# A perceiver kernel of two layers: the weights of the scan's inputs are loaded in the first stage and prepared while x is loaded

## The diff under test

The seven loads of `scan_inputs`' weights go from ScalarE's queue in that stage to the end of SyncE's loads in the first stage (`stage_cross0`); only the load of a stays. Their tiles, w_c among them, lie in `room`, an area that is allocated for the whole kernel, and that `scan_states` uses later for three of the four state tiles and `stage_tail` for v and scaled. VectorE prepares w_c and the bias before the statistics of x instead of behind the coefficients; the clamp of a comes last.

```diff
@@ stage_cross0, sync
             sp.dma_start(g.cross_cols[:, 1:2], g.dram["L1_xattn_bk"].rearrange("(p a) -> p a", a=1)).then_inc(g.cross_in, 16)
+            load_scan_weights(sp, g)
             with sp.Fori(0, T // 2 - 1) as i:
@@
+SCAN_LOADS = 7
+ROOM = 2 * DI + 2 * TAPS * DI + DB * XW + 3 * DI + 4
...
+def load_scan_weights(sp, g):
+    w_in_T, taps, _, w_x, w_dt, b_dt, cb3, rowmask = scan_weights(g)
...
+    sp.dma_start(w_in_T, g.dram["L1_attn_W_in_T"]).then_inc(g.scan_in, 16)
+    sp.dma_start(taps.rearrange("p k e -> p (k e)"), g.dram["L1_conv_T"].to_broadcast([P, TAPS * DI])).then_inc(g.scan_in, 16)
+    sp.dma_start(w_x, g.dram["L1_attn_W_x_T"].rearrange("(c p) n -> p c n", p=P)).then_inc(g.scan_in, 16)
+    sp.dma_start(w_dt, g.dram["L1_attn_W_dt_T"].to_broadcast([P, DI])).then_inc(g.scan_in, 16)
+    sp.dma_start(b_dt, row("L1_attn_b_dt").to_broadcast([P, DI])).then_inc(g.scan_in, 16)
+    sp.dma_start(cb3, row("L1_attn_conv_b").to_broadcast([3, DI])).then_inc(g.scan_in, 16)
+    sp.dma_start(rowmask, g.dram["c_rowmask"]).then_inc(g.scan_in, 16)
@@ scan_inputs
-        W_LOADS = 8
+        W_LOADS = 1
@@ scan_inputs, scalar: the issues of the seven loads are gone
-            nc.scalar.dma_start(w_in_T[:, :], g.dram["L1_attn_W_in_T"]).then_inc(w_in, 16)
...
@@ scan_inputs, vector
-            arrived_stats(nc, g, dve, x_in, stats)
-            norm_coefficients(nc, g, None, dve, ln_step, lnw)
             vec.memset(ones[:, :], 1.0).then_inc(prep, 1)
             vec.memset(cb[:, :], 0.0).then_inc(prep, 1)
             vec.memset(half[:, :], 0.5).then_inc(prep, 1)
-            dve.wait_ge(w_in, 16 * W_LOADS)
+            dve.wait_ge(g.scan_in, 16 * SCAN_LOADS)
             for k in range(TAPS):
                 vec.tensor_tensor(w_c[:, k, :], w_in_T[:, 0:DI], taps[:, k, :], ALU.mult).then_inc(prep, 1)
-            vec.tensor_scalar(a[:, :], a[:, :], 5.0, None, ALU.min).then_inc(a_step, 1)
             dve.wait_ge(prep, 3)
             split_row(vec, dve, prep, TAPS + 3, cb3[:, :], rowmask, (c_hi[:, :], c_rest[:, :], c_f[:, :]), cb[0:3, :])
+            arrived_stats(nc, g, dve, x_in, stats)
+            norm_coefficients(nc, g, None, dve, ln_step, lnw)
+            dve.wait_ge(w_in, 16 * W_LOADS)
+            vec.tensor_scalar(a[:, :], a[:, :], 5.0, None, ALU.min).then_inc(a_step, 1)
             pipeline(dve, step, 3, 1, TAPS)
@@ scan_states
-        h = [sb(f"h{q}", [P, NH, DI]) for q in range(NQ)]
+        h = [g.room[:, q * NH * DI:(q + 1) * NH * DI].rearrange("p (m d) -> p m d", m=NH) for q in range(NQ - 1)]
+        h.append(sb(f"h{NQ - 1}", [P, NH, DI]))
@@ stage_tail
-        v = sb("v", [P, GT, DI])
+        v = g.room[:, 0:GT * DI].rearrange("p (k d) -> p k d", k=GT)
-        scaled = [sb(f"scaled{k}", [P, TOK]) for k in range(4)]
+        scaled = [g.room[:, GT * DI + k * TOK:GT * DI + (k + 1) * TOK] for k in range(4)]
@@ build
+        g.room = sb("room", [P, ROOM])
+        g.scan_in = nc.alloc_semaphore("scan_in")
```

More of the change, by code:

```diff
@@ L1 @@
+import itertools
 import numpy as np
@@ L1618, in stage_scan1, with scan_weights, row @@
         stage_tail(nc, g, uz, dt)
+SCAN_LOADS = 7
+ROOM = 2 * DI + 2 * TAPS * DI + DB * XW + 3 * DI + 4
+def scan_weights(g):
+    first = list(itertools.accumulate([0, 2 * DI, TAPS * DI, TAPS * DI, DB * XW, DI, DI, DI, 3]))
+    w_in_T, taps, w_c, w_x, w_dt, b_dt, cb3, rowmask = (g.room[:, a:b] for a, b in zip(first, first[1:]))
+    by_tap = "p (k e) -> p k e"
+    return (w_in_T, taps.rearrange(by_tap, k=TAPS), w_c.rearrange(by_tap, k=TAPS), w_x.rearrange("p (c n) -> p c n", c=DB),
+            w_dt, b_dt, cb3[0:3], rowmask[0:3])
+def load_scan_weights(sp, g):
+    w_in_T, taps, _, w_x, w_dt, b_dt, cb3, rowmask = scan_weights(g)
+    def row(name):
+        return g.dram[name].rearrange("(a n) -> a n", a=1)
+    sp.dma_start(w_in_T, g.dram["L1_attn_W_in_T"]).then_inc(g.scan_in, 16)
[5 more added lines that the diff above has]
+    sp.dma_start(rowmask, g.dram["c_rowmask"]).then_inc(g.scan_in, 16)
 def scan_inputs(nc, g, uz, dt, xd, a):
@@ L1626, in scan_inputs @@
         sb, ps = tensor_makers(nc, ctx, "si")
[L1627 to L1632, removed]
+        w_in_T, taps, w_c, w_x, w_dt, b_dt, cb3, rowmask = scan_weights(g)
+        c_rest, c_f = sb("c_rest", [3, DI]), sb("c_f", [3, DI])
         c_hi, cb = sb("c_hi", [3, DI], BF16), sb("cb", [P, DI], BF16)
-        ones, rowmask = sb("ones", [P, P], BF16), sb("rowmask", [3, 3])
+        ones = sb("ones", [P, P], BF16)
         lnw = sb("lnw", [P, 4, T])
@@ L1718, in step @@
                     nc.scalar.activation(soft[:, t - 3, :], soft[:, t - 3, :], ACT.Tanh, scale=0.5).then_inc(tanh_sb, 1)
-            nc.scalar.dma_start(w_in_T[:, :], g.dram["L1_attn_W_in_T"]).then_inc(w_in, 16)
[L1721 to L1726, removed]
             nc.scalar.dma_start(a[:, :], g.dram["L1_attn_A_log"].rearrange("(a n) -> a n", a=1).to_broadcast([P, NS])).then_inc(w_in, 16)
-            nc.scalar.dma_start(rowmask[:, :], g.dram["c_rowmask"]).then_inc(w_in, 16)
             norm_coefficients(nc, g, act, None, ln_step, lnw)
```

## What the kernel has to compute

```python
xz = jnp.einsum('bld,ed->ble', x, W_in)
xc, z = (xz[..., :d_inner], xz[..., d_inner:])
xt = jnp.swapaxes(xc, 1, 2)
conv = jax.lax.conv_general_dilated(xt, conv_w, window_strides=(1,), padding=[(conv_w.shape[-1] - 1, 0)], ...)
conv = conv + conv_b[None, :, None]
u = jax.nn.silu(jnp.swapaxes(conv, 1, 2))
x_dbl = jnp.einsum('bld,ed->ble', u, W_x)
dt_raw = x_dbl[..., :1]
dt = jnp.clip(jax.nn.softplus(jnp.einsum('blo,eo->ble', dt_raw, W_dt) + b_dt), 0.0001, 10.0)
A = -jnp.exp(jnp.minimum(A_log, 5.0))
y = _selective_scan(u, dt, A, Bp, Cp)
```

## The kernel as it stood

| what | value |
|---|---|
| median of 3 runs | 1851.28 us (1850.87 to 1853.76) |
| the profiled execution: its time, its span | 1852.8 us, 1850.9 us |
| PE, PEld, DVE, ACT, POOL busy | 85%, 56%, 74%, 56%, 28% of the span |
| PE busy from 1010 to 1030 us | 0.00 of 20 us |
| DVE, ACT busy from 1010 to 1030 us | 13.21, 1.51 of 20 us |
| mean share of the DMA engines, 1010 to 1030 us | 0.62 |
| the same, 0 to 20 us and 20 to 40 us | 0.90, 0.22 |

### One profiled run, no edit

One profiled execution on the slowest core, in us unless ns is written; L12 is line 12 of the kernel. 1 busy time (PEld: TensorE's weight loads), 2 busy tenths in 40 slices (PEclk: granted clock), 3 DMA queues, 4 the chain that ended last, 5 costly groups with the idle time before them and its releaser, 6 DMA issues. The chain is left out here.

```text
span 1850.9 us, 36966 instructions
## 1 busy us (share of the span) xinstructions
PE 1577.7 (85%) x10997; PEld 1029.8 (56%) x11024; DVE 1363.3 (74%) x3830; ACT 1032.9 (56%) x2804; POOL 521.5 (28%) x559
## 2 busy tenths in 40 slices
PE   5999999999999999799897687576777775999999
PEld 3666666666666455466564576365655564444444
DVE  4777777777777666577686665799999997678766
ACT  3666666666665333344332234999999992222321
POOL 1211111111111100000000541688888880322200
PEclk9999999999999999899898799788898986999999
DMA  5111011010110910000276100000000001000000
GB/s 138 26 32 34 23 34 34 23 34 23 34 34 1 322 41 0 1 1 1 60 207 200 31 0 0 1 1 0 0 0 0 0 0 52 1 7 6 12 6 17
DMA packets 69336, 66.48 MB, mean 36 GB/s; under 512 B 5695, under 2 KB 66834, under 8 KB 69266
## 3 DMA queue, kind: packets, MB, share of 16 engines
q1 hardware_dynamic: 66598, 64.00, 11.7%
q10 hardware_dynamic: 2668, 1.62, 0.4%
HBM read 61.41 MB, written 4.19 MB: 35 GB/s over the span
## 5 line engine op out<-in xcount | busy, mean ns | idle before, releaser
L1996 PE MATMUL ss_y_ps<-ss_h,ss_diag 128*128 128x256 f32 x1024 | 265.6, 424 | 120.2 <-ACT sc_dt L1914 92.7
L1996 PEld LDWEIGHTS ss_y_ps<-ss_h,ss_diag 128*128 128x128 f32 x1024 | 216.6, 215 | 168.9 <-issue 79.1
L595 ACT ACTIVATE x_probs<-x_probs,x_neg_max 128x257 f32<-128x257 f32 x512 | 253.6, 498 | 63.2 <-DVE x_neg_max L696 63.2
L696 DVE CUSTOM_DVE_ANT_0 x_probs<-x_s_ps,x_mask_b 128x257 f32<-128x257 f32 x512 | 187.2, 422 | 132.6 <-PE x_s_ps L403 132.6
L1898 ACT ACTIVATE ss_decay<-sc_dt,sc_a 128x256 f32 (+1 forms) x496 | 207.0, 473 | 1.8 <-DVE ss_h L1961 1.8
L1952 DVE SCALAR_TENSOR_TENSOR ss_decay<-ss_decay,ss_h 128x1024 f32<-128x1024 f32 x124 | 152.3, 1228 | 27.9 <-ACT ss_decay L1898 27.6
L1908 ACT ACTIVATE ss_come<-ss_dtu,sc_xd 128x256 f32<-128x256 f32 x384 | 163.2, 507 | 4.3 <-POOL ss_dtu L1854 4.3
L1868 POOL TENSOR_TENSOR ss_diag<-all_ident,sc_xd 128x512 f32<-128x512 f32 x128 | 160.5, 1254 | 11.4 <-PE ss_y_ps L1996 1.4
L413 PE MATMUL x_pT_ps<-all_ident,x_probs 128*128 128x128 f32 x1024 | 162.1, 281 | 0.6 <-DVE x_pT L703 0.6
L703 DVE COPY x_pT<-x_pT_ps 128x512 f32<-128x512 f32 x256 | 161.2, 668 | 0.0
L1961 DVE CUSTOM_DVE_ANT_0 ss_h<-ss_come,ss_decay 128x1024 f32<-128x1024 f32 x124 | 149.9, 1210 | 0.0
(11 more groups left out here) (372 smaller groups left out, 3084.8 us busy)
## 6 DMA issues: line engine op xcount, KB each, us to landing
x_ctx_t<-ctxT SPq DMA_DIRECT2D x48, 514.0 KB, 3.8
kept_ctx_t<-ctxT SPq DMA_DIRECT2D x16, 514.0 KB, 8.1
kept_ctx_n<-ctx SPq DMA_DIRECT2D x16, 512.0 KB, 8.4
x_ctx_n<-ctx SPq DMA_DIRECT2D x16, 512.0 KB, 4.2
all_x<-x SPq DMA_DIRECT2D x4, 512.0 KB, 7.8
x_mid<-all_x SPq DMA_DIRECT2D x32, 64.0 KB, 4.1
all_x<-x_mid SPq DMA_DIRECT2D x4, 512.0 KB, 7.6
out<-all_x SPq DMA_DIRECT2D x8, 256.0 KB, 2.0
```

Source lines behind the costliest of these rows:

```text
L595: ins = nc.scalar.activation(probs[p][:, n, :], probs[p][:, n, :], ACT.Exp, scale=-1.0, bias=neg_max[p][:, n:n + 1], accum_out=sums[p][:, ...
L696: vec.tensor_tensor_reduce(probs[p][:, n, :], s_ps[:, c, 0:S2], mask_b[:, :], -1.0, -MASKED, ALU.add, ALU.min, neg_max[p][:, n:n + 1]).the ...
L1996: ins = nc.tensor.matmul(y_ps[p][:, 0:DI], diag[q][:, m, :], h[q][:, m, :], start=(q == 0 and m == 0), stop=(q == NQ - 1 and m == NH - 1))
```

## Forecast, written ahead of the run

VectorE's serial work and the load of x were taken as the bound; 5.3 us of preparation moved into the wait brings the first normalised tile to 1023.8 us, 5.9 us sooner: 1845.4 us, 8 in 10 between 1842.5 and 1849.0.

## Timing with the edit

New time over old: 0.9966, so close to no change.

The kernel after the change took 1845.38 us (median of 15 runs, 1844.03 to 1849.85), the kernel before 1852.06 us (15 runs, 1848.77 to 1856.17). The ratio is 0.9966, with a 95% interval of 0.9958 to 0.9973: 6.3 us less (5.0 to 7.8), worked out as 1852.06 us times the distance of the ratio from 1.

What follows compares the result with a forecast made beforehand.

Steps and rivals of the forecast that it cites:

- Which path bounds the place: Between 1010 and 1030 us TensorE idles, waiting for the weight preparation's last step, then the first normalised tile; everything behind hangs on it.
- The preparation fits into the wait: VectorE's 5.3 us of preparation runs from about 1009.9 to 1015.1 us, while waiting for x; statistics start 0.3 us later.
- x is there when it is asked for: With about 1.09 MB less moved beside x, the pauses of 0.6 and 0.4 us between quarters should close.
- The sum: Four quarters at 1.65 us end near 1021.7, coefficients 2.0, clamp 0.1: first normalised tile about 1023.8 instead of 1029.73.
- The cost in the first stage: Seven added issues at about 0.5 us and 1.09 MB fit the sync queue's gap from 24.7 to 39.13 us.
- The way to the slower side: First-stage traffic or a different clock after the shorter pause costs over 6 us: 1856 us; chance of over 0.2% slower 0.04.

## Looking back

### Why the prediction was right

The forecast was 1845.4 us, with 1842.5 to 1849.0 as its range, and 1845.38 us was measured. The main cause of the 6.3 us is that VectorE's preparation of the scan's weights, 5.1 us of work, now runs in a time in which VectorE had only waited for x. With the weights loaded early but the preparation left behind the coefficients, the first normalised tile came 18.25 us after x was asked for; with the preparation moved ahead as well, 13.55 us: 4.70 us from the order. The other 1.6 us (19.85 to 18.25) came from the 1.09 MB of weights that no longer move beside x. Taken the other way round the shares are a little different: with early weights, the new order and four large loads issued again beside x it was 14.60 us, so 5.25 us of the gain stayed with that traffic kept, and 1.05 us went with it. Neither share follows from the other addresses: with the shared room alone the stretch took 19.82 us, and the kernel 1851.36 us beside 1852.27, a ratio of 0.9994 (0.9983 to 1.0004).

- *Which path bounds the place:* it was said that TensorE stands still until VectorE has the weights prepared and the first tile normalised, so that what VectorE gains is gained by everything behind. Right: from the first normalised tile to the end it was 821.17 us before and 821.32 after, with the same granted clock in each part. The pause of TensorE got 6.3 us shorter, the clock in it was 0.50 both times (the lower level, 1.2 GHz), and 0.92 on average in the 135.27 us behind it both times.
- *The preparation fits into the wait:* it was to run from 0 to 5.2 us after the start of the stage and to delay the first statistics by 0.3 us. Right: it ended at 5.19 us and the statistics began at 5.23, where they had begun at 4.95 before.
- *x is there when it is asked for:* the pauses between the quarters were to close, since less is moved beside x. They closed, but less traffic is not the whole reason. With the early loads alone, in the old order, the pause before the third quarter closed and the one before the second stayed, 0.69 us. That one closes because VectorE now comes later: in that run the first quarter was in at 3.98 us and the second at 6.31, where the change asks for them at 5.23 and about 6.8. With the four large loads issued again beside x the pauses came back, 0.22 and 0.57 us, and the tile came at 14.60 us. The Trainium skill, "DMA: Bandwidth & Descriptors", section "Issuing engines are not separate DMA queues", says that transfers started by different engines end up on the same 16 DMA engines and interleave. The traces agree: with those loads on ScalarE's queue the quarters of x on SyncE's landed 7.5 us after their issue (median of the four), without them 6.3.
- *The sum:* 13.9 us to the first normalised tile were forecast (1023.8 less 1009.88), 13.55 measured. The term that was a little off is the statistics: four times 1.65 us, 6.6, was taken from groups of eight that stood apart; 32 in a row take 6.29. So 5.9 us were forecast and 6.3 measured, in the stage as in the ratio. That the forecast time was met to 0.02 us is luck: it started from a median of 3 runs, 1851.28 us, and the 15 runs gave 1852.06, so an error of 0.8 us in the start made up for one of the same size in the difference of the medians.
- *The cost in the first stage:* none was forecast. Right: the seven issues lie between 24.92 and 27.95 us, the next load of context is issued at 39.03 us instead of 39.13. Between 20 and 40 us the share of the DMA engines rose from 0.22 to 0.44, and TensorE was busy for 18.00 us both times. The start of the stage that reads x back moved by up to 3.2 us from one profiled execution to another, with no relation to the early loads that the six profiles show.
- *The way to the slower side:* added traffic in the first stage, or a clock changed by the shorter pause, was given as the strongest. Neither cost anything that the profiles show. A nearer danger had not been named: the preparation put first while its weights are still loaded beside x. That took 1859.64 us, 7.9 us more in the stage than before, since VectorE gets its weights only 14.57 us after its start. In the kernel before, VectorE asked for them 14.88 us after the start: with the loads late, the old order was the good one.

### What to carry to other kernels

Fixed work on weights that stands behind a load can be put into the wait for that load, but only if its own operands are in by then; move the load of the operands first, and check the landing in a trace before the order is turned. Take the gain as the idle time that is filled, not as the work that is moved: here 5.1 us of work were moved, and with the weights loaded early VectorE waited 3.98 and 0.69 us for x, so the new order could gain 4.67 us and gained 4.70. And split such a change by both its parts: one part alone gave 1.6 us, the other alone lost 7.9, both together gave 6.3.

### What the runs showed of the hardware that was not expected

- Two small loads landed late here when bulk was ahead of them on their queue. With the new order but the seven loads left beside x, the mask of three rows, issued last of seven on ScalarE's queue at 1012.47 us, is what the profile puts at the end of the wait at 1023.17 us, 10.7 us later. The load of a, 8 KB, shows it with a pair: 4.3 us from issue to landing in the change, where it is alone on ScalarE's queue, and 10.9 us with the seven loads ahead of it. Whether the bulk ahead on the queue does it or the larger traffic in all wasn't tried. These are the lines of the DMA view, of the change first and then of the kernel with the seven loads beside x:

```profile
sc_a<-L_attn_A_log ACTq DMA_DIRECT2D x1, 8.0 KB, 4.3
```
```profile
sc_a<-L_attn_A_log ACTq DMA_DIRECT2D x1, 8.0 KB, 10.9
```

- Busy DMA engines aren't DMA engines at their rate: in that kernel a share of about 1 stood beside 415 GB/s from 1014 to 1016 us and beside 133 GB/s from 1020 to 1022. Which loads slowed it wasn't tried.
- 32 statistics of 128x128 take VectorE 6.29 us in a row, and 6.49 to 6.57 us in the kernels where waits cut them into three groups.
